# A token, attention and expert kernel: new instruction order in the sequence loop, a mask in quadrants, one-hots by column

## The edit

- The pieces of a step stand in a new order on TensorE, ScalarE, VectorE and GpSimd. Values are weighed wholly in the step of `back`, as are the transposes of probability blocks 2 and 3; the attention output is turned in the bank AV and not in PT[1].
- The mask of a score block is put in by four 64x64 matmuls of 512 columns, one for each quadrant of the array, in place of two 128x128 ones.
- The slot one-hots are made a column at a time, f16, with the token's number as factor in the same instruction, in a ring of 32; the separate multiplies on GpSimd and ScalarE are gone, and the table has one token number in place of a place and a pair.
- The first expert's preparation lies at other places of the last steps, in smaller portions.
- The setup of the weights stands inside the first `early` step, behind a separate semaphore for `proj`.

```diff
 # TensorE
             def scores(at, two):
-                for q in (2 * two, 2 * two + 1):
-                    eng.matmul(S[q % 2][:, :], identb[:, :], causal[:, :], start=True, stop=False, skip_group_check=True)
+                for c in range(2):
+                    for r in range(2):
+                        rows, half = slice(r * HP, (r + 1) * HP), slice(c * HP, (c + 1) * HP)
+                        eng.matmul(S[r][half, :], identb[rows, rows], causal[rows, r ^ c, :], start=True, stop=False,
+                                   skip_group_check=True)
...
 # order of a step on TensorE (pieces by name)
-scores(mid,0); weigh_values(back,1); O(chosen); probs_turn(mid,0); zT(front); embT(early); probs_turn(mid,1);
-rows_turn(back); scores(mid,1); qk(front); lg(early); turn(back); weigh_values(mid,0); v(front); h(early);
-probs_turn(mid,2); probs_turn(mid,3)
+scores(mid,0); embT(early); probs_turn(back,2); v(mid); probs_turn(back,3); O(chosen); scores(mid,1); zT(front);
+weigh_values(back,0); weigh_values(back,1); qk(front); rows_turn(back); probs_turn(mid,0); probs_turn(mid,1);
+h(early); turn(back); lg(early)
 # on VectorE
-row_max 0,1; differences 1; nmF, z (front); hidden, statistics (chosen); attn (back); row_max 2,3; differences 3;
-c_w (past); nmO (chosen); keys (front); top 8, choice mask (chosen); statistics (early)
+row_max 0,1; differences 1; nmF, z (front); hidden, statistics (chosen); row_max 2,3; differences 3; nmO (chosen);
+attn (back); keys (front); statistics (early) mixed with c_w (past); top 8, choice mask (chosen)
 # on ScalarE
-probs_move(back) 2,3; v (mid); exps(mid,0); av_row (back); y_t (front); emb_t (early); probs_move(mid) 0,1;
-new_base (front); exps(mid,2); attn_t; q_t (front); x2 (chosen)
+exps(mid,0); softmax of past; probs_move(back) 2,3; v (mid); emb_t (early); y_t (front); av_row (back);
+new_base (front); q_t (front); exps(mid,2); probs_move(mid) 0,1; attn_t; x2 (chosen)
...
 # VectorE, the slot one-hots
-                eng.tensor_tensor(onehot_hi[:, u, 0:GROUP * TILES]..., iota_tile..., hi..., ALU.is_equal).then_inc(oh_hi, 1)
-                eng.tensor_tensor(onehot_lo[:, u, :]..., iota_lo..., lo..., ALU.is_equal).then_inc(oh_lo, 1)
+            for c in range(PAIRS):
+                if c >= RING:
+                    eng.wait_ge(tab_mm, c - RING + 1)
+                eng.tensor_scalar(onehot_lo[:, c % RING, :], iota_h[:, :], lo_f[:, c:c + 1], None, ALU.is_equal).then_inc(oh_lo, 1)
+                eng.tensor_scalar(onehot_hi[:, c % RING, 0:TILES], iota_h[:, 0:TILES], hi_f[:, c:c + 1], token_of[:, c:c + 1], ALU.is_equal,
+                                  ALU.mult).then_inc(oh_hi, 1)
...
 # ScalarE, the first expert's six weight pieces (scale_piece, first_part)
-                if tail in (4, 5, 6):      # pieces 2 * tail - 8 and 2 * tail - 7, at the end of the step
+                if tail == 4:              # pieces 0, 1 and 2, at three places of the step
+                if tail == 5:              # pieces 3 and 4, at two places
+                if tail == 6:              # piece 5, at the end
```

More of the change, by code:

```diff
@@ L36 @@
 NEG = -1e30
+HP = P // 2
 QUARTERS, QH = 4, 4
@@ L63 @@
 XW = D + 2
-GROUP = 8
+RING = 32
 SCALE = HD ** -0.5
@@ L519, in _ @@
                               pattern=[[-HD, 8]], channel_multiplier=1).then_inc(const_q, 1)
-            eng.wait_ge(const_q, 4)
+            for r in range(2):
+                eng.wait_ge(const_q, 4 + r)
+                rows = causal[r * HP:(r + 1) * HP, 1, :]
+                eng.affine_select(out=rows, in_=rows, compare_op=ALU.is_ge, fill=NEG, base=(1 - r) * HP,
+                                  pattern=[[0, QH], [-1, P]], channel_multiplier=1).then_inc(const_q, 1)
+            eng.wait_ge(const_q, 6)
             eng.affine_select(out=headmask[:, :], in_=headmask[:, :], compare_op=ALU.is_ge, fill=0.0, base=HD - 1,
@@ L582, in step @@
[L582 to L587, removed]
-            run_sequences(step, eng)
[L592 to L598, removed]
@@ new lines, in step @@
+                if early is not None:
+                    eng.wait_ge(emb_in[early.u], 32 * (early.k + 1))
+                    wait(eng, z_sb, early.i - 1)
+                    eng.tensor_tensor(both_emb[:, early.u, :], pair_emb[:, early.u, 0:RANK], pair_emb[:, early.u, RANK:2 * RANK],
+                                      ALU.add).then_inc(both_e, 1)
+                if tail == 4:
+                    eng.wait_ge(order_sb, 1)
+                    early_expert.append(expert_at(eng, 0))
+                    second_weights(0, early_expert[0], 0)
@@ L656, in _ @@
         def _(eng):
-            eng.wait_ge(const_q, 5)
+            eng.wait_ge(const_q, 7)
             eng.wait_ge(const_v, N_CONST)
[L659 to L667, removed]
@@ L693, in _, with setup @@
-            mm.then_inc(r_fold, 1)
-            eng.wait_ge(r_put, 2)
+            eng.wait_ge(ld_proj, 32)
+            def setup():
+                for c in range(KC):
+                    eng.wait_ge(p_mid, 1)
+                    mm = eng.transpose(AV[:, c * RANK:(c + 1) * RANK], centred[:, c * P:(c + 1) * P], ident[0:RANK, 0:RANK])
+                mm.then_inc(p_turned, 1)
+                eng.wait_ge(ld_att, N_ATT)
+                eng.wait_ge(r_mean, 1)
+                for c in range(KC):
+                    mm = eng.matmul(PT[0][:, 0:EXPERTS], mean_of, rw_s[:, c, 0:EXPERTS], start=(c == 0), stop=(c == KC - 1))
+                mm.then_inc(r_mean_ps, 1)
+                for m in range(KC):
+                    for c in range(KC):
+                        mm = eng.transpose(S[0][:, (m * KC + c) * P:(m * KC + c + 1) * P], wo_s[:, c, m * P:(m + 1) * P], ident[:, :])
+                mm.then_inc(r_turned, 1)
+                for m in range(KC):
+                    mm = eng.transpose(S[1][:, m * P:(m + 1) * P], proj_s[:, m * P:(m + 1) * P], ident[:, :])
+                mm.then_inc(r_turned, 1)
+                eng.wait_ge(p_scaled, 2 * KC)
+                for c in range(KC):
+                    mm = eng.matmul(FB[0:ZN, :], centred_t[:, c, :], wqk_s[:, c, :], start=(c == 0), stop=(c == KC - 1))
+                mm.then_inc(fold_ps, 1)
+                for c in range(KC):
+                    mm = eng.matmul(OB[0:ZN, 0:D], centred_t[:, c, :], wv_s[:, c, :], start=(c == 0), stop=(c == KC - 1))
+                mm.then_inc(fold_ps, 1)
+                eng.wait_ge(r_flat, 2)
+                eng.wait_ge(r_centred, 1)
+                for n in range(KC + 1):
+                    for m in range(KC):
+                        turned_w = wo_t[:, m, n * P:(n + 1) * P] if n < KC else proj_t[:, m, :]
+                        mm = eng.matmul(PT[1][:, n * EXPERTS:(n + 1) * EXPERTS], turned_w, centred_r[:, m, :], start=(m == 0),
+                                        stop=(m == KC - 1))
+                mm.then_inc(r_fold, 1)
+                eng.wait_ge(fold_sb, 3)
+                eng.wait_ge(r_put, 2)
@@ L699, in scores @@
                     eng.wait_ge(k_sb, at.i + 1)
-                wait(eng, exp_sb, 2 * at.i + two)
-                wait(eng, dif_sb, 2 * at.i + two)
-                for q in (2 * two, 2 * two + 1):
-                    eng.matmul(S[q % 2][:, :], identb[:, :], causal[:, :], start=True, stop=False, skip_group_check=True)
+                waits_apart(eng, (const_q, 7), (exp_sb, 2 * at.i + two), (dif_sb, 2 * at.i + two))
+                for c in range(2):
+                    for r in range(2):
+                        rows, half = slice(r * HP, (r + 1) * HP), slice(c * HP, (c + 1) * HP)
+                        eng.matmul(S[r][half, :], identb[rows, rows], causal[rows, r ^ c, :], start=True, stop=False,
+                                   skip_group_check=True)
                 for m in range(KC):
@@ L724, in weigh_values @@
                     eng.wait_ge(v_sb, at.i + 1)
-                    wait(eng, attn_sb, at.i)
+                    eng.wait_ge(attnT_sb, at.i + 3)
                 for h in range(8 * two, 8 * two + 8):
@@ L744, in step @@
                     scores(mid, 0)
-                if back is not None:
-                    weigh_values(back, 1)
+                if tail == 0:
+                    eng.wait_ge(counted, EARLY)
+                    wait(eng, hid_sb, chosen.i)
+                    eng.matmul(OB[:, 2 * D - EXPERTS:2 * D], onesb[:, :], cum_h[:, EARLY, :], start=True, stop=True).then_inc(ones_ps, 1)
+                if early is not None:
+                    eng.wait_ge(emb_in[early.u], 32 * (early.k + 1))
+                    wait(eng, q_sb, early.i - 1)
+                    wait(eng, k_sb, early.i - 1)
+                    eng.transpose(FB[:, P:2 * P], pair_emb[:, early.u, :], ident[:, :]).then_inc(embT_ps, 1)
+                if back is not None:
+                    probs_turn(back, 2)
+                if mid is not None:
+                    if front is not None:
+                        eng.wait_ge(f_bn, front.i + 1)
+                    wait(eng, sum_sb, mid.i + 1)
```

(161 more changed lines are left out.)

343 lines of the change are left out of this document (164 added, 179 removed).

## What the kernel has to compute

```python
h1, h2 = (tok * 31 + 7) % 16384, (tok * 131 + 13) % 16384
h = 0.5 * (weight[h1] @ proj + weight[h2] @ proj)            # [32, 128, 256]
y = layernorm(layernorm(h)) * ln_w + ln_b
q, k, v = y @ wq, y @ wk, y @ wv                             # 16 heads of 16
p = softmax(q @ k.T / sqrt(16) + causal)
h = h + (p @ v) @ wo + layernorm(h)                          # attention adds its own input
x = layernorm(h)
w, e = top_k(softmax(x @ router.T), 2)                       # 2 of 8 experts, inner size 704
h = h + sum_k w_k * (silu(x @ gate[e_k].T) * (x @ up[e_k].T)) @ down[e_k].T
```

## The kernel as it stood

| | before |
|---|---|
| median of 3 runs | 888.34 us (886.40 to 891.56) |
| the profiled execution | 890.64 us, span 888.9 us, mean granted clock 0.945 |
| TensorE matmul busy | 786.0 us, 88% of the span |
| VectorE busy | 654.1 us, 74% |
| ScalarE busy | 552.8 us, 62% |
| GpSimd busy | 484.4 us, 54% |

### One profiled run, no edit

The page is one execution under the profiler, slowest core; times in us unless marked ns, Lnnn a source line. Parts: engine busy times, 40 slices in busy tenths (PEclk is TensorE's granted clock), DMA queues, the critical chain, the costliest instruction groups (busy, mean ns, idle before and its releaser), DMA issues. The chain is left out here.

```text
span 888.9 us, 29899 instructions
## 1 busy us (share of the span) xinstructions
PE 786.0 (88%) x9293; PEld 659.0 (74%) x9294; DVE 654.1 (74%) x1877; ACT 552.8 (62%) x1328; POOL 484.4 (54%) x672
## 2 busy tenths in 40 slices
PE   3799999999999999851359999999999999999995
PEld 2566666666666676640259989999899999999994
DVE  2358888888888888966968878889787766666663
ACT  1256666666666666643257877778778655555552
POOL 3335555555555555315637767767677745554443
PEclk9599999999999999975579999999999999999998
DMA  6304884111111110000002332322322333222332
GB/s 177 101 14 117 230 234 130 30 30 30 30 30 30 30 35 27 26 24 30 1 22 41 51 47 38 47 41 41 47 39 46 50 51 47 43 42 45 47 48 24
DMA packets 48932, 49.14 MB, mean 55 GB/s; under 512 B 14736, under 2 KB 43408, under 8 KB 48880
## 3 DMA queue, kind: packets, MB, share of 16 engines
q0 software_dynamic: 15680, 20.80, 15.1%
q1 hardware_dynamic: 33200, 27.69, 10.8%
HBM read 30.60 MB, written 17.86 MB: 55 GB/s over the span
## 5 line engine op out<-in xcount | busy, mean ns | idle before, releaser
L875 PE MATMUL bank<-region,gu_all 128*128 128x128 f16 x4686 | 277.6, 219 | 5.8 <-DVE region L1457 3.2
L875 PEld LDWEIGHTS bank<-region,gu_all 128*128 x4686 | 268.1, 97 | 13.3 <-issue 9.4
L627 POOL DMA_INDIRECT out_hidden<-region,row_idx x71 | 119.3, 1681 | 76.0 <-DVE region L1487 45.3
L899 PE MATMUL bank<-down_all,region 128*128 x1207 | 144.0, 273 | 3.5 <-DVE region L1469 2.6
L1457 DVE SCALAR_TENSOR_TENSOR region<-bank,tile_gain,region 128x384 f32<-128x384 f32 x142 | 86.5, 615 | 64.0 <-ACT region L1105 49.6
L899 PEld LDWEIGHTS bank<-down_all,region 128*128 128x128 f16 x1207 | 115.2, 98 | 17.1 <-issue 4.7
L1102 ACT ACTIVATE region<-bank,tile_gain 128x384 f32<-128x384 f32 (+1 forms) x142 | 74.6, 525 | 79.5 <-PE bank L875 75.4
L947 ACT ACTIVATE region<-bank,region 128x128 f32<-128x128 f32 x256 | 73.2, 369 | 58.1 <-DVE region L1184 58.1
L1184 DVE TENSOR_REDUCE region<-bank 128x4 f32<-128x512 f32 x128 | 82.4, 685 | 35.7 <-PE bank L707 35.6
L616 POOL DMA_INDIRECT region<-normed_tokens,tok_idx x71 | 71.1, 1001 | 59.2 <-DVE tok_idx L1482 18.9
L717 PE MATMUL bank<-ident,region 128*128 128x128 f32 x512 | 75.8, 283 | 23.9 <-ACT region L947 23.9
(11 more groups left out here) (226 smaller groups left out, 1449.7 us busy)
## 6 DMA issues: line engine op xcount, KB each, us to landing
gu_all<-in_gate_up SPq DMA_DIRECT2D x16, 352.0 KB
normed_tokens<-x_row SPq DMA_DIRECT2D x32, 129.0 KB, 2.4
gu_all<-in_gate_up SPq DMA_DIRECT2D x16, 256.0 KB
down_all<-in_down SPq DMA_DIRECT2D x8, 512.0 KB
out_hidden<-hidden SPq DMA_DIRECT2D x32, 128.0 KB, 2.3
region<-normed_tokens,tok_idx POOLq DMA_INDIRECT x71, 2.9
out_hidden<-region,row_idx POOLq DMA_INDIRECT x71
region<-in_emb,gathered_idx POOLq DMA_INDIRECT x64, 2.6
```

What stands on the lines that cost most here:

```text
L627: eng.indirect_dma_start(out=out, out_offset=bass.IndirectOffsetOnAxis(ap=row_idx[:, at.u:at.u + 1], axis=0), in_=y_s[:, at.u, :], in_offs ...
L875: mm = eng.matmul(out, parts[c][w_part], xe_t[:, at.u, (x_part * KC + c) * P:(x_part * KC + c + 1) * P], start=(c == 0 and x_part + w_part ...
L899: mm = eng.matmul(bank[6][:, 0:D], h_part[:, half, c * P:(c + 1) * P], parts[c][w_part], start=(half == 0 and c == 0 and h_part is h_hi an ...
```

## Timing with the edit

The edit saved 4.3% of the run time.

| | before | after |
|---|---|---|
| median | 887.86 us (4 runs) | 850.81 us (848.22 to 852.59, 4 runs) |
| ratio, 95% interval | | 0.9574 (0.9532 to 0.9617) |
| the profiled execution | 890.64 us, span 888.9 us | 852.47 us, span 850.7 us |

What follows compares the result with a forecast made beforehand. The prediction took VectorE's own 9.1 us a step to bound the loop. Gains of 27 (loop) + 4 (behind it) + 5 (one-hots) + 1 (conversion) + 2 (start) = 39 us off 888.3 gave 849 us, range 835 to 872.

Steps and rivals of the forecast that it cites:

- two engines that wait for each other: Old attention loop: TensorE 95% and VectorE 84% busy, neither saturated; VectorE idle 0.94 us a step for the scores.
- the ring: Old attention loop: a step runs through TensorE and VectorE, which wait for each other inside it.
- the floor of the new step: Attention loop: VectorE's own work, 9.1 us, bounds the step; with its small gaps a step near 10.0 us.
- The quadrants overlap and give 0.4 us a step: Score mask on TensorE: four 64x64 quadrants overlap, saving some 0.2 us of each 0.52 us block, twice a step.
- The step falls to about 10.0 us: Attention loop: from 10.87 us a step to near 10.0, about 0.85 x 32 = 27 us gained.
- Behind the loop about 4 us come back: Behind the loop: VectorE waits 6.66 us while ScalarE prepares the first expert; spreading that out returns about 4 us.
- The one-hots get 5 us shorter: Slot one-hots, set by VectorE alone: 21 us become 64 x 0.24 = 16 us by columns.
- The start gives 2 us: Kernel start: the first token work runs while weights load, gaining about 2 us.
- a way in which the kernel would become slower: Whole kernel: the strongest opposing case, 888 + 26 - 7 = 907 us; slower was given 0.07.
- a chain through ScalarE: Attention loop, opposing case: the new order makes a chain through ScalarE's copies, adding 0.4 us a step; slower 0.07.
- quadrants that run one after another: Score mask, opposing case: the quadrants do not overlap, another 0.4 us a step; slower 0.07.
- fixed costs of 128 short VectorE instructions: Slot one-hots, opposing case: the short instructions' fixed costs eat the one-hot gain of 5 us; slower 0.07.

## Afterwards

### Why the prediction was right, and where a step of it missed

The forecast was 849 us and 850.8 were measured, with a ratio of 0.9574 (0.9532 to 0.9617) to the kernel before. That the total is so near is luck in part, because misses cancel. The one-hots missed by 7.8 us, and the start and the way from the loop to the one-hots gave 6.2 us more than forecast. Inside the loop the steady step gained more than forecast, and the last four steps gave that back.

**The main cause of the gain is the new order of the pieces in a step, which turned a loop in which TensorE and VectorE waited for each other into one that TensorE sets alone.** A steady step fell from 11.04 to 9.87 us. With the old mask put back into the new order it is 10.14 us, so the order, with the change of banks that belongs to it, carries 0.90 us of the 1.17 and the quadrants 0.27. That TensorE sets the new step is shown three ways: it is 162.7 of 165 us busy there; with the longer mask it is 165.0 of 165 us busy and the kernel takes 5.6 us more than the same order with quadrants on the same chip; and one VectorE memset of 0.27 us more in each step costs nothing (ratio 0.9582 against 0.9574). The same memset in the old order cost 6.4 us (ratio 1.0069, 1.0047 to 1.0092).

Point by point:

- *The forecast read the old loop as two engines that wait for each other, 0.94 us a step of it VectorE for the scores.* Right. The memset in the old order shows it: VectorE's 0.27 us made the step 0.17 us longer. So does the old order with quadrants alone, 888.6 us, ratio 0.9983 (0.9963 to 1.0002): 0.36 us of TensorE's time a step was taken away, and the step fell by 0.13 us. In the profile the wait of TensorE for ScalarE's exponentials grew by 0.08 us a step, which suggests that ScalarE belongs to the ring too; where the rest went is open.
- *VectorE's own work, 9.1 us a step, is the floor of the new step, and small gaps bring it near 10.0.* This step named the wrong engine. TensorE is the floor: 162.7 of 165 us busy, while VectorE is busy 141.25 of 165 us, 8.4 us a step, and took 0.27 us more in each step without cost. The forecast's own row had TensorE 95% busy, 10.3 us of its 10.87; less 0.4 us for the quadrants this is 9.9 us, and 9.87 were measured. That 10.0 came out of VectorE's 9.1 and an allowance for gaps is luck.
- *The quadrants overlap and give 0.4 us a step.* They overlap: four matmuls of 512 columns hold TensorE 0.34 us, where two held it 0.52, so four in turn would take about 1.04. The Trainium skill, "TensorEngine Tiling (Array Packing)", section Tiling Modes, lists 64x64 as four tiles that work independently, and the trace agrees in kind. But the block did not fall to half, the time of one matmul of 512 columns (0.26 us); it lost a third, and in the kernel the quadrants gave 0.27 us a step.
- *The step falls to about 10.0 us, 0.85 us less, 27 us over 32 steps.* The loop did give 27.9 us, yet not so. Mis-sized first: the old step is 11.04 us, and the 10.87 were a single interval of a loop whose steps differ in turn; a mean over 20 steps gives 11.04. The new step is 9.87 us. The first 27 steps gained 33.4 us, 3.3 of them in the first one alone, and the way from the first to the second row maxima of the last sequence gained 3.4 us.
- *Nothing was forecast to be lost in the loop.* This step failed: the last four steps took 54.6 us in place of 45.7. The first expert is measured there by reductions of 0.84 us or more on VectorE. The kernel before had one ahead of each block's row maxima, and the change put two in a row ahead of the first of a step. TensorE, which now sets the step, waited 2.1 and 2.2 us for what follows them, and with each of these waits its granted clock fell to 0.50 for about 10 us. With one of the two reductions moved to where VectorE waits anyway, these steps took 45.4 us and the kernel 843.3 us (ratio 0.9467, 0.9435 to 0.9499); by an estimate from the two traces a third of the difference is the shorter waits and two thirds are the clock. The Trainium skill, "TensorE: Matmul & The Clock Gate", section Part 1, The HAM clock gate, says that the throttled state is the default and that activity releases the throttle. The rows agree: in these steps the clock fell only where TensorE was waiting or had just waited, and it came back while TensorE was busy throughout.
- *Behind the loop about 4 us come back from the first expert's preparation in smaller portions.* VectorE's wait before the residual sum (`hidden`) was 2.60 in place of 6.66 us, which is the 4 us. From the last row maxima to the first one-hot 6.2 us were gained in all. The placement on ScalarE was not tried alone.
- *The one-hots get 5 us shorter, since 0.15 and 0.09 us a column follow from the widths.* Wrong: they got 2.8 us longer, 23.8 for 20.9 us. A column costs 0.165 + 0.205 us. Widths do not scale at this size: an instruction of 16 elements cost 0.13 to 0.14 us, one of 128 elements 0.16, and the second operation in the high one-hot 0.06. The forecast's 0.09 us was an eighth of an instruction of 568 elements, which pays the fixed part once. The Trainium skill, "VectorE: DVE Perf Modes", section The TRN2 errata, says that instructions with sources in SBUF pay a fixed extra latency each; the measured times bear that out.
- *The conversion after the one-hots gets 1 us shorter.* From the last one-hot to the token numbers it is 1.6 us shorter (2.4 us in place of 4.0), and of this 1.0 us is left at the end of the kernel, with the whole expert stage in it.
- *The start gives 2 us.* It gave 6.0. The setup ended at the same time in both (the copy into `proj_r` at 21.15 and 21.22 us), but the first scores followed at 31.68 us in the old kernel and at 25.64 in the new one. The old kernel began with the first sequence's projection and statistics only then, which took it to 25.35 us, and its key and query products ran at a granted clock of 0.50 (2.04 us); the new one had projection and statistics behind it, and the same products took 1.16 us. The mechanism was the one forecast, its size was three times as large.

The forecast named a way in which the kernel would become slower. Two parts of it, a chain through ScalarE and quadrants that run one after another, did not come; the third, fixed costs of 128 short VectorE instructions, did.

### What to carry to other kernels

- In a software pipeline in which two engines wait for each other, taking work from one of them gives little (0.13 us of 0.36 here); first find an order in which one engine never waits, then every piece taken off that engine counts (0.27 of 0.36). A small instruction added to the other engine, in both orders, tells which case you have.
- Once one engine sets the loop, look at the odd steps, where extra work is put in: a block of 1.7 us of another engine's work, ahead of what that engine waits for, in three steps cost 9 us. A dip of the granted clock shows such a place.
- Do not scale the time of a wide VectorE instruction down to a narrow one. From one start to the next it was 0.13 to 0.16 us for 16 to 128 elements with one operation, and 0.21 us with two.

### What the runs showed of the hardware

- TensorE's granted clock fell from 1.00 to 0.50 with waits of only 2.13 and 2.22 us in a loop that was 98.6% busy, and was still at 0.50 in the 8 us that followed, in which TensorE was busy throughout. The length of the wait alone did not decide it. With the first expert's two reductions set apart a wait of 1.36 us was followed by a fall of about 7 us; with the old mask in the new order a wait of 2.03 us was followed by none, and in the kernel before one of 1.45 us (at 360.42 us) by none.
- The wide one-hot of 568 elements took 0.75 us before GpSimd's multiply began, and 1.68 us while it ran, in the kernel before (timelines of both engines):

```profile
422.74 1.98 POOL L596 TENSOR_TENSOR region<-region,iota_pair 128x568 bf16<-128x568 f32 x1 [4.47 <-DVE region L1404]
```
```profile
423.64 1.68 DVE L1404 TENSOR_TENSOR region<-iota_tile,region 128x568 f32<-128x568 f32 x1
```

That GpSimd's multiply causes this is argued from the two rows; no run left it out alone. The change took GpSimd out of this stage, and the narrow instructions took longer all the same: 64 x (0.75 + 1.21) / 8 = 15.7 us would be the grouped one-hots undisturbed, an estimate from these two durations that was not run, and that leaves out where the factor would then be multiplied.

- In the changed kernel the conversion of the tiles' expert numbers, 71 elements, took 1.75 us, where the kernel before took 0.18 us for the same one. It ended with GpSimd's split of the first expert's last piece of weights (413.50 and 413.45 us), which now runs there. The same conversion took 1.75 or 1.76 us in each of the five kernels with the new order, each time beside GpSimd's split, and 0.18 in each of the three with the old one. I take most of it for a wait inside the instruction, which the profile shows as busy time, but no run tested it. The timeline after:

```profile
411.75 1.75 DVE L1459 CAST exp_of<-region 1x71 int32<-1x71 f32 x1
...
411.81 1.64 POOL L547 TENSOR_TENSOR down_all<-scaled,down_all 128x768 f32 x1
```
